# Another order of the work ahead of the first scatter, experts read one at a time, and 64 more products of zeros

### What is the reference?

```python
def _L0_xattn_ref(h, adj_raw, Wq, Wk, gamma_raw):          # h: ctx_512 (4, 256, 64); adj_raw: layernorm(x)
    Q = (h @ Wq.T).reshape(b, n, H, d).transpose(0, 2, 1, 3)   # H = 4, d = 16
    K = (h @ Wk.T).reshape(b, n, H, d).transpose(0, 2, 1, 3)
    sim = jnp.einsum('bhnd,bhmd->bnm', Q, K) / (jnp.sqrt(jnp.float32(d)) * H)
    k = max(1, int(n * TOP_K_RATIO))                           # 76 of 256
    threshold = jax.lax.top_k(sim, k)[0][:, :, -1:]
    A = jax.nn.sigmoid(sim) * (sim >= threshold)
    A = (A + jnp.swapaxes(A, -1, -2)) * 0.5
    gamma = jax.nn.sigmoid(gamma_raw)
    return (1.0 - gamma) * adj_raw + gamma * A

def _L0_ffn_ref(hidden_states, gate_w, w_gate, w_up, w_down):  # E = 2 experts, D = 256, FF = 1024
    logits = x @ gate_w.T
    probs = jax.nn.softmax(logits, axis=-1)
    sel = jnp.argmax(probs, axis=-1)
    top_w = jnp.take_along_axis(probs, sel[:, None], axis=-1)
    g = jnp.einsum('td,efd->etf', x, w_gate)
    u = jnp.einsum('td,efd->etf', x, w_up)
    y = jnp.einsum('etf,edf->etd', jax.nn.silu(g) * u, w_down)
    return jnp.einsum('etd,te->td', y, onehot(sel) * top_w)

x = x + _L0_xattn_ref(ctx_512, _layernorm(x), Wq, Wk, gamma_raw)   # x: (4, 256, 256)
x = x + _L0_ffn_ref(_layernorm(x), gate_w, w_gate, w_up, w_down)
```

### Which lines change?

Ahead of the first scatter the order on four engines is another. TensorE mixes batch 0 before it projects batch 3, and counts before it forms the last similarities; inside unit 0 and the later segments it counts ahead of the transposes of h. ScalarE does the gate's difference earlier, centres batch 0 ahead of the copies of batch 3 and moves four weight splits behind them. GpSimd does the gate before its first split, waits for the kept values of a batch before (not after) a split or the scale, and does split 6 after the second scatter. VectorE ranks one round of batch 3 instead of two ahead of the moments of batch 2. TensorE reads the expert of each unit where the unit comes, not all of a segment's at once. The 13 products of zeros at the start stay; 22 come behind the first similarities, 12 behind the last projection, and 30 ahead of unit 0.

```diff
--- before.py
+++ after.py
@@ -50,7 +50,7 @@
     NUX = 4
     NOWHERE = 4 * TOK
 
-    WARM = 13
+    WARM = (13, 22, 12, 30)
     MIXED_AT = (0, 1, 0)
     assert B == 4 and R == 2 and KD == 2 and E == 2 and G == 2 and UNITS == 9
 
@@ -208,24 +208,39 @@
             def __init__(self, eng):
                 self.eng, self.front = eng, 0
 
-            def segment(self, b):
+            def arrive(self, b):
                 eng = self.eng
                 eng.wait_ge(count_ready, b + 1)
                 n1 = eng.value_load(count1[0:1, b:b + 1], min_val=0, max_val=N * (b + 1))
-                picks = []
                 if b < B - 1:
-                    full = held(eng, (N * (b + 1) - n1) // P, 0, R * (b + 1))
-                    for u in SEGMENTS[b]:
-                        z = held(eng, (full - self.front + UNITS - 2) // (UNITS - 1), 0, 1)
-                        block = held(eng, self.front + (1 - z) * (UNITS - 1 - u), 0, UNITS - 1)
-                        picks.append((block, held(eng, 1 - z, 0, 1)))
-                        self.front = held(eng, self.front + z, 0, u + 1)
+                    self.full = held(eng, (N * (b + 1) - n1) // P, 0, R * (b + 1))
                 else:
-                    full = held(eng, (TOK - n1 + P - 1) // P, 0, TOK // P)
-                    for i, u in enumerate(SEGMENTS[b]):
-                        z = (full - self.front - i + UNITS - 2) // (UNITS - 1)
-                        picks.append((held(eng, self.front + i, 0, UNITS - 1), held(eng, 1 - z, 0, 1)))
-                return n1, picks
+                    self.full = held(eng, (TOK - n1 + P - 1) // P, 0, TOK // P)
+                return n1
+
+            def of_expert_0(self, u):
+
+                if late(u):
+                    return (self.full - self.front - (u - SEGMENTS[-1][0]) + UNITS - 2) // (UNITS - 1)
+                return held(self.eng, (self.full - self.front + UNITS - 2) // (UNITS - 1), 0, 1)
+
+            def passed(self, u, z):
+                if not late(u):
+                    self.front = held(self.eng, self.front + z, 0, u + 1)
+
+            def expert(self, u):
+                z = self.of_expert_0(u)
+                expert = held(self.eng, 1 - z, 0, 1)
+                self.passed(u, z)
+                return expert
+
+            def block(self, u):
+                if late(u):
+                    return held(self.eng, self.front + u - SEGMENTS[-1][0], 0, UNITS - 1)
+                z = self.of_expert_0(u)
+                block = held(self.eng, self.front + (1 - z) * (UNITS - 1 - u), 0, UNITS - 1)
+                self.passed(u, z)
+                return block
 
         block = stack.enter_context(nc.Block())
 
@@ -243,14 +258,15 @@
 
             schedule = Schedule(sp)
             for b in range(B):
-                n1, picks = schedule.segment(b)
+                n1 = schedule.arrive(b)
+                blocks = [schedule.block(u) for u in SEGMENTS[b]]
                 if b == B - 1:
                     sp.wait_ge(pad_ready, 2)
                     hole = sp.snap(TOK - n1, min_val=0, max_val=TOK)
                     sp.dma_start(sorted_rows[bass.ds(hole, P), :], pad[:, :]).then_inc(pad_in, 16)
                     sp.wait_ge(pad_in, 16)
                 sp.wait_ge(sorted_in[b], 16 * R)
-                for u, (blk, _) in zip(SEGMENTS[b], picks):
+                for u, blk in zip(SEGMENTS[b], blocks):
                     if u >= NUX:
                         sp.wait_ge(out_stored[u - NUX], 16)
                     sp.dma_start(ux[:, u % NUX, :], sorted_rows[bass.ds(blk * P, P), :]).then_inc(u_in[u], 16)
@@ -395,13 +411,10 @@
 
             schedule = Schedule(pe)
 
-            def experts(b):
-                _, picks = schedule.segment(b)
-                return dict(zip(SEGMENTS[b], (e for _, e in picks)))
-
-            def segment(b, expert):
+            expert = {}
+
+            def segment(b):
                 units = SEGMENTS[b]
-                upcoming = None
                 first, end = G * units[0], G * (units[-1] + 1)
                 if not drawn_early(b):
                     transpose_x(units[0])
@@ -417,43 +430,50 @@
                     ahead = n // G + 1 if n % G == G - 1 and n // G + 1 in units else None
                     if ahead is not None:
                         transpose_x(ahead)
+                        expert[ahead] = schedule.expert(ahead)
+                    if n == placed_at(b):
+                        count_before(b + 1)
                     if first <= n - 1 < end:
                         transpose_h(n - 1)
                     if n == end and drawn_early(b + 1):
                         transpose_x(units[-1] + 1)
+                    if n == end and b < B - 1:
+                        schedule.arrive(b + 1)
                     if first <= n - 2:
                         down(n - 2, expert[(n - 2) // G])
                     if n == end and b < B - 1:
-                        upcoming = experts(b + 1)
+                        expert[units[-1] + 1] = schedule.expert(units[-1] + 1)
                     if n == end and drawn_early(b + 1) and not late(units[-1] + 1):
                         mix_x(b + 2)
                         subtract_x(units[-1] + 1)
                     if ahead is not None and not late(ahead) and not whole(ahead):
                         subtract_x(ahead)
-                    if n == placed_at(b):
-                        count_before(b + 1)
-                return upcoming
 
             pe.wait_ge(zeros_ready, 1)
-            keep_warm(WARM)
+            keep_warm(WARM[0])
             project(0)
             similarities(0)
+            keep_warm(WARM[1])
             project(1)
             pe.wait_ge(const_ready, 1)
             mix_x(0)
             similarities(1)
-            for t in range(2, B):
-                project(t)
-                similarities(t)
+            project(2)
+            similarities(2)
             mix_kept(0)
+            project(3)
+            keep_warm(WARM[2])
             count_before(0)
+            similarities(3)
             mix_x(1)
+            keep_warm(WARM[3])
             for i in range(PIECES):
                 pe.wait_ge(w_in[i], 32)
             pe.wait_ge(sim_copied, R * B)
-            expert = experts(0)
+            schedule.arrive(0)
+            expert[0] = schedule.expert(0)
             for b in range(B):
-                expert = segment(b, expert)
+                segment(b)
 
         @block.scalar
         def _(act):
@@ -662,22 +682,20 @@
             mix_ln1(0)
             copy_projections(1)
             split_gate_up(1)
+            centre_gate()
             copy_sim(1)
             copy_projections(2)
             split_gate_up(2)
             copy_sim(2)
+            moments_of_x(1)
+            split_gate_up(3)
+            centre(0)
             copy_projections(3)
-            centre_gate()
-            split_gate_up(3)
-            moments_of_x(1)
+            sigmoid2(1)
             copy_sim(3)
-            split_gate_up(4)
             mix_ln1(1)
-            split_gate_up(5)
-            centre(0)
-            sigmoid2(1)
-            split_gate_up(6)
-            split_gate_up(7)
+            for i in range(4, PIECES):
+                split_gate_up(i)
             moments_of_x(2)
             split_down(0)
             split_down(1)
@@ -844,7 +862,7 @@
                 rank(0, n)
 
 
-            ahead = (1, 1, 2, 0)
+            ahead = (1, 1, 1, 0)
             for t in range(B):
                 last = t == B - 1
                 keep_top(t)
@@ -958,21 +976,20 @@
             nc.gpsimd.tensor_scalar(minus_ident[:, :], ident[:, :], -1.0, None, ALU.mult).then_inc(const_ready, 1)
 
             scale_of_x(0)
-            split_gate_up(0)
             pool.wait_ge(gate_in, 16)
             nc.gpsimd.tensor_tensor(gate_sb[:, 0, :], gate_sb[:, 0, :], gate_sb[:, 1, :], ALU.subtract).then_inc(gate_apart, 1)
+            split_gate_up(0)
             split_gate_up(1)
+
+            pool.wait_ge(kept_ready, 1)
             split_gate_up(2)
-
-            pool.wait_ge(kept_ready, 1)
             scale_of_x(1)
             rstd_of_x1(0)
             sort_rows(0)
             for i in range(3, 6):
                 split_gate_up(i)
+            pool.wait_ge(kept_ready, 2)
             scale_of_x(2)
-            pool.wait_ge(kept_ready, 2)
-            split_gate_up(6)
 
             for b in range(B):
                 units = SEGMENTS[b]
@@ -985,6 +1002,7 @@
                     if n == placed_at(b):
                         sort_rows(b + 1)
                         if b == 0:
+                            split_gate_up(6)
                             split_gate_up(7)
                             scale_of_x(3)
                     if first <= n - 2 and (n - 2) % G == G - 1:
```

### What does the profiler show before the change?

How to read it: one execution, slowest core, us unless ns; L and a number is a source line. 1 busy time by engine, 2 the same in 40 slices (tenths; PEclk the granted TensorE clock), 3 DMA queues, 4 the chain that set the end, 5 groups by cost and what they waited for, 6 DMA issues and landing times.

```text
span 154.0 us, 2393 instructions
## 1 busy us (share of the span) xinstructions
PE 124.6 (81%) x589; PEld 93.5 (61%) x589; DVE 97.0 (63%) x340; ACT 82.5 (54%) x180; POOL 70.1 (46%) x101
## 2 busy tenths in 40 slices
PE   7628988350499586999967999999799999999970
PEld 4313445230245364788846887886687898888870
DVE  0499994699996899997899246921014353243420
ACT  3167368799583993568274539445137163261410
POOL 6038660649989797644652166916130002020022
PEclk9955555555569999999999999999999999999999
DMA  3799996001100012000030000220201001000000
GB/s 78 237 319 377 401 401 241 0 2 69 35 0 6 2 69 69 34 0 4 35 103 35 0 34 6 106 69 2 73 34 35 0 0 37 1 0 32 0 6 34
DMA packets 6157, 11.50 MB, mean 75 GB/s; under 512 B 959, under 2 KB 3391, under 8 KB 6144
## 3 DMA queue, kind: packets, MB, share of 16 engines
q1 hardware_dynamic: 4960, 8.94, 17.4%
q0 software_dynamic: 816, 2.12, 3.9%
q10 hardware_dynamic: 368, 0.30, 0.6%
HBM read 9.10 MB, written 2.38 MB: 74 GB/s over the span
## 4 chain that ended last, share of the span: by engine, by line
PE 57%; DMA 9%; issue 4%; POOL 3%; ACT 2%; POOLq 1%; DVE 1%; SPq 0%; DVEq 0%
PE gu_ps L360 27%; PE y_ps L384 8%; PE y_ps L391 7%; PE gu_ps L352 6%; DMA sorted_rows<-rows,dest 5%; DMA ux<-sorted_rows 4%; PE ht_ps L370 4%; POOL sorted_rows L917 2%; PE mix_ps L310 2%; PE xt_ps L331 2%; PE mix_ps L302 1%; ACT rows L521 1%; POOL h L924 1%; POOLq L60 1%; PE xt_ps L337 1%
## 5 line engine op out<-in xcount | busy, mean ns | idle before, releaser
L719 DVE MAX8 top<-left 128x8 f32<-128x256 f32 x72 | 26.4, 404 | 0.0
L937 POOL DMA_INDIRECT out_dram<-o,ux x9 | 9.1, 1006 | 38.0 <-DVE o L821 33.9
L729 DVE MATCH_REPLACE8 left<-top,left 128x256 f32<-128x256 f32 x64 | 25.4, 400 | 0.0
L571 ACT ACTIVATE silu<-gu_ps,ux 128x512 f32<-128x512 f32 x18 | 12.4, 689 | 22.1 <-PE gu_ps L360 20.0
L880 POOL TENSOR_TENSOR gu_lo<-gu_raw,gu_hi 128x512 fp32r<-128x512 f32 x16 | 20.1, 1280 | 5.6 <-ACT gu_hi L536 5.5
L804 DVE SCALAR_TENSOR_TENSOR h<-gu_ps,w2r,silu 128x512 f32<-128x512 f32 x8 | 6.0, 751 | 24.2 <-PE gu_ps L360 24.2
L360 PE MATMUL gu_ps<-gu_hi,xt_hi 128*128 x64 | 21.1, 410 | 0.2 <-DVE h L804 0.2
L384 PE MATMUL y_ps<-d_raw,ht_f 128*128 x80 | 19.2, 383 | 1.5 <-issue 1.5
L360 PE MATMUL gu_ps<-gu_hi,xt_lo 128*128 x64 | 20.1, 395 | 0.0
L360 PE MATMUL gu_ps<-gu_lo,xt_hi 128*128 x64 | 20.1, 395 | 0.0
L924 POOL TENSOR_TENSOR h<-h,silu 128x512 f32<-128x512 f32 x10 | 13.0, 1297 | 8.9 <-ACT h L583 8.8
(11 more groups left out here) (121 smaller groups left out, 236.1 us busy)
## 6 DMA issues: line engine op xcount, KB each, us to landing
gu_raw<-w_gate_up_dram SPq DMA_DIRECT2D x8, 512.0 KB, 10.5
d_raw<-w_down_dram SPq DMA_DIRECT2D x8, 256.0 KB, 11.1
ux<-sorted_rows SPq DMA_DIRECT2D x9, 130.0 KB, 2.0
rows<-x_dram SPq DMA_DIRECT2D x1, 768.0 KB, 10.5
rows<-x_dram SPq DMA_DIRECT2D x1, 256.0 KB, 4.5
h<-gate_w_dram ACTq DMA_DIRECT2D x1, 256.0 KB, 6.7
ctx_sb<-ctx_t_dram SPq DMA_DIRECT2D x1, 192.0 KB, 7.5
out_dram<-o,ux POOLq DMA_INDIRECT x9, 2.4
```

What stands on the lines that cost most here:

```text
L571: nc.scalar.activation(silu[:, n % 2, :], gu_ps[2 * (n % 2)][:, :], ACT.Silu, scale=ux[:, n // G % NUX, RSTD:RSTD + 1]).then_inc(silu_read ...
L719: ins = nc.vector.max(top8[:, n % 2, r, :], of)
L729: removed[r] = step(nc.vector.match_replace(left[:, r, :], top8[:, n % 2, r, :], of, LOWEST))
L937: nc.gpsimd.indirect_dma_start(out=out[:, :], out_offset=bass.IndirectOffsetOnAxis(ap=ux[:, u % NUX, ID:ID + 1].bitcast(U32), axis=0), in_ ...
```

### How long did it take before?

| | before |
|---|---|
| median of 3 runs | 155.92 us (155.58 to 157.14) |
| the profiled execution's own time | 155.76 us |
| its span in the trace | 154.0 us |
| busy: PE, PEld, DVE, ACT, POOL | 124.6, 93.5, 97.0, 82.5, 70.1 us |
| granted TensorE clock from 0 to 5, 5 to 10, 10 to 45, 45 to 50 us | 1.00, 0.75, 0.50, 0.99 |
| PE busy in 0 to 60 us, and in 60 to 154 us | 40.25, 85.23 us |

### What did the forecast say?

Bound by latency, not PE, up to about 60 us, then PE nearly full. Earlier mixing of batch 0 and part of the clock's 2 us, against the zeros' cost: 3.5 to 5.6 us less, likeliest 4.7; 151.2 us, between 149.2 and 154.0.

### Did it help?

Run time went down by 3.5%.

The changed kernel took 150.60 us (median of 4 runs, 149.70 to 151.56) against 155.75 us before: 0.9652 of the time before, 95% interval 0.9552 to 0.9753. The profiled execution took 149.71 us with a span of 148.0 us (155.76 and 154.0 before); the four runs' spans go from 147.9 to 149.8 us.

What follows compares the result with a forecast made beforehand.

Steps and rivals of the forecast that it cites:

- The main mechanism: Head up to about 60 us: bound by latency, not PE; what it gains should reach the end almost whole.
- the sum: Whole kernel: all gains and costs together, 3.5 to 5.6 us less, likeliest 4.7.
- the largest term: Mixing of batch 0: VectorE idles 3.21 us for it; mixed at once, VectorE goes on 3.6 to 4.2 us earlier.
- Kept values beside a split on GpSimd: Ahead of batch 0's mixing: 2.02 us beside a weight split, 0.88 without; there at 22.4 us instead of 23.5.
- the step that missed: Clock at unit 0: zeros make its first eight products 2 us shorter, of which only part counts.
- a harmless delay: Early projections in the head: the 22 zeros delay only these, which have slack.
- The price of the 12 and the 30: Zeros at 0.228 us each: the 12 take 2.7 us, holding counting about 1.7 us; the 30 take 6.8 us.
- a late unit 0: Start of unit 0: the 30 zeros (6.8 us) ahead of it can hold it.
- the head's gain: Time won up to about 60 us: should reach the end almost whole, as PE is nearly full from there.
- The way to 157 us: Ahead of unit 0: clock stays half, 30 zeros end near 41 us, unit 0 starts 1 us later; slower 0.07.
- the term that was mis-sized: TensorE's reading of experts one by one: moves some tenths about.

### Why was the prediction right, and which steps missed?

The forecast was 151.2 us, 149.2 to 154.0, against 155.92 us; 150.6 us was measured. The main mechanism was as forecast, but that the sum came so close is partly luck: it counted on the head of the kernel for all of the gain, and a third of it by the spans, nearly half by the ratios, arose behind the first scatter, from changes that the forecast put at some tenths.

**The main cause is that the mixing of batch 0 starts 4 us earlier on TensorE** (26.07 to 21.90 us). Before, it stood in TensorE's queue behind the last projections and similarities, which ran at half clock:

```profile
21.63 1.11 PE L273 MATMUL gu_ps<-ctx_sb,wqk_sb 64*64 64x256 f32 x2
22.53 1.06 PE L278 MATMUL gu_ps<-ctx_sb,wqk_sb 64*64 64x256 f32 x2
24.09 2.04 PE L290 MATMUL gu_ps<-qk_sb 64*128 64x256 f32 x4 [0.50 <-issue]
```

The kept values that the mixing needs were there 2.5 us before it began (21.51 + 2.02 = 23.53 us). So of the 4.2 us some 2.5 are the queue, 1.1 the shorter kept values, and 0.5 VectorE's earlier start in that execution; the first two were not taken apart by a run. The forecast named this wait as the largest term and sized it at 3.6 to 4.2 us on VectorE; there it was 4.2 us (28.18 to 24.01), the 0.5 us included. The first scatter was put at 29.5 to 30.5 us and came at 29.52. With the order of TensorE, ScalarE and GpSimd ahead of the first scatter put back and no added zeros, the mixing was at 25.59 us, the first scatter at 33.26 us, and the kernel took 154.21 us, 0.9837 of before, against 0.9652 with everything.

**Kept values beside a split on GpSimd.** The values that VectorE keeps for the mixing were forecast to fall from 2.02 to 0.88 us; measured 0.88. The Trainium skill, "GPSIMD Engine Reference", section 1 (Specifications), says that GpSimd and VectorE share SBUF interfaces and contend where a VectorE instruction has two inputs in SBUF. The traces agree for this operation, which reads two such tiles: 2.02 us beside the split, 0.88 without. In the old order with the 22 zeros alone it took 0.88 us as well, because the split was over by then; so the faster clock shortened the kept values too.

**The zeros: the step that missed.** The forecast gave them 2 us at unit 0, partly hidden, and saw nothing in the early 22 but a harmless delay. At unit 0 it was right: its first eight products took 3.70 us, and 5.72 us without the 64 zeros. But in the new order that is worth little: without the 64 the changed kernel took 0.9671 of the time before, with them 0.9652, and the spans of the two profiled executions are 149.3 and 148.0 us. In the old order the 22 alone took the kernel to 0.9701, with the mixing at 22.35 us, and the 12 and 30 alone to 0.9964, although unit 0's first eight products did fall to 3.70 us. So the forecast looked for the clock's worth at unit 0 alone, and missed that the clock also shortens TensorE's queue ahead of the mixing, the very wait that the new order ends. That cost the sum nothing, since this wait can be ended only once.

One thing stays open. Of 13 runs of the kernel before, six are listed with a mean granted clock of 0.99 to 1.00, the other seven with 0.87, yet the six took 155.19 to 156.92 us and not 151. Whether their head ran at full clock is not shown, as there is no trace of one of the six; and a listed 1.00 need not mean full speed, as the 13 zeros at the start (1.00, and 0.228 us each) show.

**The price of the 12 and the 30.** The forecast took 0.228 us for each product of zeros, the price of the 13 at the start. The 12 came near it (2.48 us, 0.207 each), the 30 took 4.59 us in place of 6.8 (0.153 each), and the 22 only 2.58 us (0.117 each, at full clock). It allowed up to 1.7 us on the counting, and a late unit 0. Measured: the counting began 1.2 us behind the selection that it waits for (26.89 to 28.12 us), and the block of unit 0 was taken up behind the 30 zeros at 36.99 us. Neither showed in the end: ScalarE was free for unit 0 only at 37.4 us with the zeros and 37.3 us without. That is also why the head's gain did not pass on whole, as the forecast had it: of 4.2 us at the first scatter 3.2 reached unit 0's first products. The way to 157 us that the forecast named (30 zeros at half clock hold unit 0 until 41 us) needed the clock at half then; it was full from 35 us on.

**Behind the first scatter: the term that was mis-sized.** The forecast put this at "some tenths" for the reading of experts. With the order ahead of the first scatter put back, the span was still 1.8 us below before. A part is the reading: with the experts of a segment read at once, TensorE again stood for 1.00 us between down products (1.09 before), worth 0.6 us at the start of the last segment. Another 1.0 us arises between the second and third scatter (21.2 us before, 20.2 us with the late changes alone). VectorE's rows of batch 2 show where, first before, then with the late changes alone:

```profile
64.27 1.92 DVE L743 SCALAR_TENSOR_TENSOR sig<-sim,top,sig 128x256 f32<-128x256 f32 x2
...
69.00 0.74 DVE L753 TENSOR_TENSOR sig<-sig,mix_ps 128x256 f32<-128x256 f32 x2
...
73.66 0.16 DVE L789 TENSOR_TENSOR dest<-place,mix_ps 128x2 uint32<-128x2 f32 x1 [1.42 <-PE mix_ps L323]
```

```profile
63.89 0.88 DVE L759 SCALAR_TENSOR_TENSOR sig<-sim,top,sig 128x256 f32<-128x256 f32 x2
...
67.41 0.75 DVE L769 TENSOR_TENSOR sig<-sig,mix_ps 128x256 f32<-128x256 f32 x2 [1.19 <-PE mix_ps L326]
...
71.44 0.16 DVE L805 TENSOR_TENSOR dest<-place,mix_ps 128x2 uint32<-128x2 f32 x1 [0.78 <-PE mix_ps L339]
```

The kept values are shorter (1.92 to 0.88 us), one round of ranking instead of two stands ahead of the moments, and the places wait less for the counting, which now comes ahead of the transposes. The third scatter, which waited for the places before, then stands behind a product on GpSimd. These parts weren't taken apart.

**What the spans add up to.** Late changes 1.8 us (154.0 to 152.2), head's order 2.9 us (152.2 to 149.3), zeros 1.3 us (149.3 to 148.0). These are single profiled executions, and executions of one kernel differ by as much as the last step: the spans of the changed kernel go from 147.9 to 149.8 us. By the ratios the late changes give 1.6% of the time before, the head's order 1.7%, and the zeros 0.2%, which isn't resolved.

### What carries over to other kernels?

Ask of a wait whether the engine that is waited for was idle or busy just before: a row without idle time ahead of it says that its queue, not its input, holds it, and then either another order or a faster clock in that queue ends the wait, but not both twice. Products that only keep the clock up are worth their place ahead of work that something waits for: here 22 of them in one early gap gave 0.970 of the time. Where another engine bounds what follows they may give little: the 12 and 30 alone gave 0.996.

### What did the runs show of the hardware?

- The 22 products of zeros, 2.58 us of work, kept the granted clock at 1.00 from 5 to 15 us in the old order (0.75 and 0.50 before), although they ended at 10.1 us; 3% of the kernel's time hung on that. The Trainium skill, "TensorE: Matmul & The Clock Gate", section "What's actually happening", says that the array runs at 1.2 GHz when idle or cold and at 2.4 GHz when busy. The two levels agree with the granted clocks of 0.50 and 1.00, but not all of the rest: in the kernel before, the clock stayed at 0.50 from 15 to 25 us while TensorE was busy for 9.0 of the 10 us.
- In the old order with all 77 zeros the clock was at half again for most of unit 0's first eight products (5.39 us, mean granted clock 0.68), behind a gap of 2.23 us; with the 12 and 30 alone it was full behind a gap of 2.02 us (3.70 us). The same block in the same place doesn't bring the same clock.
- An operation of VectorE on 128x3 elements took 1.39 us beside a product on GpSimd in the run with the 12 and 30 zeros alone, and 0.27 us in the kernel before. The cause is read from the overlap in time; no run isolated it.
